# Per-batch matrices split as they leave PSUM and transposed by DMA instead of TensorE, on one core

### What does this kernel compute?

```python
x = x + _L0_xattn_ref(_layernorm(x), ctx_1024, ctx_1024, ...)
...
def proj(t):
    x = layer_norm(t, ln_g, ln_b) @ w_in.T          # 512 -> 8 heads x 128
...
dots = jnp.einsum('hqnd,hqmd->hqnm', f_q, f_k)
cosine_sim = dots / (qn[..., :, None] * kn[..., None, :])
q_ratio = 2.0 * jnp.minimum(q_var, 1.0) / (q_var + 1.0)
k_ratio = 2.0 * jnp.minimum(k_var, 1.0) / (k_var + 1.0)
var_component = jnp.einsum('hqn,hqm->hqnm', q_ratio, k_ratio)
cov_component = cosine_sim * decorr_scale           # one number per head
mixed = cw * cosine_sim + vw * cov_component + ww * var_component
out = jnp.einsum('hqnm,hqmd->hqnd', mixed, f_v)     # f_v is f_k here
...
out = out @ w_out.T + b_out
x = x + _L0_ffn_ref(_layernorm(x), ...)             # one routed 512x512 matrix
```

### What was edited?

A batch's matrix is no longer copied in f32. ScalarE writes its f16 high half `ah` (scaled by 2 S_M) straight from PSUM, VectorE its low half `al` from the same banks, and the six columns of sums are copied by themselves in six small activations, ahead of the high halves. SyncE transposes `ah` and, after ScalarE has halved it, `al`, each of 128 x 1024, by one DMA transpose each. GpSimd forms (ah^T - ah) and (al/2 + (al/2)^T) in two halves each, and VectorE makes of them the low part that is multiplied in place of `ml`; `ah` stands in place of `mh`. The transposes on TensorE and the sum on VectorE that read bank 7 are gone. The first outer product of a batch waits for VectorE's low halves of the batch before as well. `key_m_out` stands ahead of `key_normalise` in every ScalarE step, and `key_ratio` behind the new sums and `key_low` on GpSimd. The new low halves stand between `key_stats(T, 0)` and `key_stats(T, 1)` on VectorE. The same steps are done for the last batch between the output's first steps.

The diff, with unchanged context cut:

```diff
@@ -345,10 +346,9 @@
         cv.at = at_qs
-        cv.at = at_qs
         kx = cv.f16(H * MC).rearrange("p (h m) -> p h m", h=H)
-        mh = cv.f16(HD).rearrange("p (h d) -> p h d", h=H)
-        ml = cv.f16(HD).rearrange("p (h d) -> p h d", h=H)
+        ah = cv.f16(2 * HD).rearrange("p (b h d) -> p b h d", b=2, h=H)
+        ms = cv.f32(H * 6).rearrange("p (h k) -> p h k", k=6)
         assert cv.at <= at_qc
...
@@ -591,6 +598,19 @@
+                def key_high_turn(b):
+                    sp.wait_ge(k_ah, len(MM) * b + len(MM))
+                    wait(sp, k_u, 2 * b)
+                    sp.dma_start_transpose(out=ahT.rearrange("p (h d) -> p h d", h=H),
+                                           in_=ah[:, b % 2].rearrange("p h d -> p (h d)")).then_inc(k_aht, 16)
+                def key_low_turn(b):
+                    sp.wait_ge(k_alh, b + 1)
+                    wait(sp, k_sl, 2 * b)
+                    sp.dma_start_transpose(out=alT.rearrange("p (h d) -> p h d", h=H), in_=al).then_inc(k_alt, 16)
                 def key_step(T):
@@ -612,9 +632,17 @@
                         query_hat_turn(QT - 1)
+                    for b in ended(T - 6):
+                        key_high_turn(b)
+                    for b in ended(T - 7):
+                        key_low_turn(b)
                 over_tiles_of_keys(key_step)
...
                     key_turn(T)
+                    for b in ended(T - 4):
+                        key_high_turn(b)
+                    for b in ended(T - 5):
+                        key_low_turn(b)
@@ -635,6 +663,9 @@
                         sp.dma_start(rs[part * FR:part * FR + FR, g, :], rows_of[src, half, :]).then_inc(ld_rs[stack_of(g)], 16)
+                key_high_turn(NB - 1)
+                key_low_turn(NB - 1)
@@ -723,15 +754,20 @@
                     dst = ksum[:, :, one(b), :].rearrange("p h a k -> p h (a k)")
-                    nc.gpsimd.tensor_tensor(dst, msb[:, :, 0:2], msb[:, :, RC:RC + 2], ALU.add).then_inc(k_sum, 1)
+                    nc.gpsimd.tensor_tensor(dst, ms[:, :, 0:2], ms[:, :, 2:4], ALU.add).then_inc(k_sum, 1)
                     pool.wait_ge(k_sum, 2 * b + 1)
-                    nc.gpsimd.tensor_tensor(dst, dst, msb[:, :, RC + 2:MC], ALU.add).then_inc(k_sum, 1)
-                def key_m_low(b, g):
-                    hs = slice(g * HH, g * HH + HH)
-                    pool.wait_ge(k_mh, 2 * b + g + 1)
-                    nc.gpsimd.tensor_tensor(ml[:, hs, :], msb[:, hs, 2:RC], mh[:, hs, :], ALU.subtract).then_inc(k_ml, 1)
+                    nc.gpsimd.tensor_tensor(dst, dst, ms[:, :, 4:6], ALU.add).then_inc(k_sum, 1)
+                def key_turned_less_high(b, g):
+                    pool.wait_ge(k_aht, 16 * b + 16)
+                    nc.gpsimd.tensor_tensor(half_of(ahT, g), half_of(ahT, g), half_of(ah[:, b % 2].rearrange("p h d -> p (h d)"), g),
+                                            ALU.subtract).then_inc(k_d1, 1)
+                def key_lows(b, g):
+                    pool.wait_ge(k_alt, 16 * b + 16)
+                    nc.gpsimd.tensor_tensor(half_of(alT, g), half_of(alT, g), half_of(al, g), ALU.add).then_inc(k_d2, 1)
@@ -832,19 +868,22 @@
                         key_half_high(T - 1)
-                        key_ratio(T - 1)
                     else:
...
                         query_ratio(QT - 1, LASTQ)
+                    for g in range(2):
+                        for b in ended(T - 4):
+                            key_turned_less_high(b, g)
+                        for b in ended(T - 5):
+                            key_lows(b, g)
                     if there(T + 2):
...
                         query_hat_low(QT - 1, LASTQ)
+                    if there(T - 1):
+                        key_ratio(T - 1)
                     for b in ended(T - 4):
                         key_sum_out(b)
-                    for g in range(2):
-                        for b in ended(T - 5 - g):
-                            key_m_low(b, g)
                     if T in (NKT - 4, NKT - 3):
@@ -877,8 +916,9 @@
                         pool.wait_ge(x_wol, H)
-                        key_m_low(NB - 1, 0)
-                        key_m_low(NB - 1, 1)
+                        for g in range(2):
+                            key_turned_less_high(NB - 1, g)
+                            key_lows(NB - 1, g)
                 over_out_tiles(out_step)
@@ -948,6 +988,7 @@
                         wait(pe, k_mev, b)
+                        wait(pe, k_al, len(MM) * b)
                     if T == 0:
@@ -960,35 +1001,23 @@
-                def key_turn_m(b, g):
-                    pe.wait_ge(k_mev, b + 1)
-                    if g == 0:
-                        wait(pe, k_uel, 2 * b)
-                        if b == 0:
-                            pe.wait_ge(corr_dve, LESS_COLUMNS[1])
-                    else:
-                        pe.wait_ge(k_sym, 2 * b + 1)
-                    for n in range(HH):
-                        last = nc.tensor.transpose(UU[:, n * D:n * D + D], msb[:, g * HH + n, 2:RC], ident[:, :])
-                    last.then_inc(k_turned, 1)
                 def key_apply(b, g):
-                    pe.wait_ge(k_ml, 2 * b + g + 1)
+                    pe.wait_ge(k_sl, 2 * b + g + 1)
                     if b == 0:
...
                         pe.wait_ge(q_ht[1], hats_turned(QT - 2))
+                        pe.wait_ge(corr_dve, LESS_COLUMNS[1])
                     if g == 0:
-                        pe.wait_ge(k_sym, 2 * b + 2)
+                        wait(pe, k_uel, 2 * b)
                     elif b < NB - 2:
...
                         h, dst = g * HH + n, products_of(b, g)[:, n * NQ:n * NQ + NQ]
-                        nc.tensor.matmul(dst, mh[:, h, :], qh[:, h, at], start=(n == 0), stop=False, skip_group_check=True)
-                        nc.tensor.matmul(dst, mh[:, h, :], ql[:, h, at], start=False, stop=False, skip_group_check=True)
-                        last = nc.tensor.matmul(dst, ml[:, h, :], qh[:, h, at], start=False, stop=(n == HH - 1), skip_group_check=True)
+                        nc.tensor.matmul(dst, ah[:, b % 2, h, :], qh[:, h, at], start=(n == 0), stop=False, skip_group_check=True)
+                        nc.tensor.matmul(dst, ah[:, b % 2, h, :], ql[:, h, at], start=False, stop=False, skip_group_check=True)
+                        last = nc.tensor.matmul(dst, ahT[:, h * D:h * D + D], qh[:, h, at], start=False, stop=(n == HH - 1), skip_group_check=True)
                     last.then_inc(k_u, 1)
@@ -1133,8 +1162,6 @@
                     for g in range(2):
-                        for b in ended(T - 3 - g):
-                            key_turn_m(b, g)
                         for b in ended(T - 6 - g):
@@ -1162,7 +1189,6 @@
                 rank_product(0, range(HH, H)).then_inc(x_rb, 1)
-                key_turn_m(NB - 1, 0)
                 pe.wait_ge(net_dve, FEAT_READY)
@@ -1171,11 +1197,11 @@
                 nc.tensor.transpose(N_H1T, h1[0:H, :], ident[0:H, 0:H]).then_inc(net_pe, 1)
+                pe.wait_ge(k_al, len(MM) * NB)
                 out_turn_ratios(0, 0, groups_of(0))
...
                 rank_product(1, range(3, 5))
-                key_turn_m(NB - 1, 1)
                 pe.wait_ge(net_dve, DIAG_READY)
@@ -1329,19 +1355,25 @@
                     act.wait_ge(k_m, products[last_of[b]] - (len(pieces[last_of[b]]) - 1))
-                    wait(act, k_ml, 2 * b)
+                    wait(act, k_u, 2 * b - 2)
+                    for g, bank in enumerate(MM):
+                        hs = heads_of(g)
+                        high = bank[:, 0:(hs.stop - hs.start) * MC].rearrange("p (h m) -> p h m", m=MC)[:, :, 2:RC]
+                        nc.scalar.activation(ah[:, b % 2, hs, :], high, ACT.Copy, scale=S_A).then_inc(k_ah, 1)
+                def key_half_low(b):
+                    act.wait_ge(k_al, len(MM) * b + len(MM))
+                    nc.scalar.activation(al, al, ACT.Copy, scale=0.5).then_inc(k_alh, 1)
+                def key_sums_out(b):
+                    act.wait_ge(k_m, products[last_of[b]] - (len(pieces[last_of[b]]) - 1))
                     wait(act, k_sum, 2 * b)
                     for g, bank in enumerate(MM):
-                        hs = slice(g * MB, min(g * MB + MB, H))
-                        w = (hs.stop - hs.start) * MC
-                        last = nc.scalar.activation(msb[:, hs, :], bank[:, 0:w].rearrange("p (h m) -> p h m", m=MC), ACT.Copy, scale=S_M)
+                        hs = heads_of(g)
+                        sums = bank[:, 0:(hs.stop - hs.start) * MC].rearrange("p (h m) -> p h m", m=MC)
+                        nc.scalar.activation(ms[:, hs, 0:2], sums[:, :, 0:2], ACT.Copy, scale=S_M)
+                        last = nc.scalar.activation(ms[:, hs, 2:6], sums[:, :, RC:MC], ACT.Copy, scale=S_M)
                     last.then_inc(k_mev, 1)
-                def key_m_high(b, g):
-                    hs = slice(g * HH, g * HH + HH)
```

(69 more changed lines are left out.)

### Where does the old version spend its time?

The page is one execution under the profiler, slowest core; times in us unless marked ns, Lnnn a source line. Parts: engine busy times, 40 slices in busy tenths (PEclk is TensorE's granted clock), DMA queues, the critical chain, the costliest instruction groups (busy, mean ns, idle before and its releaser), DMA issues.

```text
span 1629.6 us, 38402 instructions
## 1 busy us (share of the span) xinstructions
PE 1591.4 (98%) x10831; PEld 881.3 (54%) x10831; DVE 1338.4 (82%) x5428; ACT 1213.6 (74%) x3463; POOL 1140.6 (70%) x3057
## 2 busy tenths in 40 slices
PE   5999999999999999999999999999999999999999
PEld 2554445555555555555555555555555555544444
DVE  8998988898888988888888889888888888744444
ACT  6888877787888888888888888888888888522222
POOL 6889768777777877877777777778777778522221
PEclk9999999999999999999999999999999999999999
DMA  5887843333333333333333333333333332033333
GB/s 188 174 170 149 146 98 73 82 81 79 79 82 79 88 80 79 82 82 82 82 79 83 81 79 85 82 79 88 79 79 81 82 86 63 22 100 100 96 98 97
DMA packets 344866, 150.56 MB, mean 92 GB/s; under 512 B 308322, under 2 KB 309245, under 8 KB 344656
## 3 DMA queue, kind: packets, MB, share of 16 engines
q1 hardware_dynamic: 340908, 141.30, 38.8%
q10 hardware_dynamic: 3748, 6.82, 1.1%
HBM read 67.16 MB, written 6.55 MB: 45 GB/s over the span
## 4 chain that ended last, share of the span: by engine, by line
PE 82%; POOL 8%; issue 5%; DVE 3%; ACT 1%; DMA 1%; SPq 0%; POOLq 0%; DVEq 0%; ACTq 0%
PE bank L234 21%; PE bank L235 21%; PE bank L236 21%; PE bank L957 6%; PE bank L959 5%; PE bank L973 2%; POOL scratch L676 1%; PE bank L1006 1%; PE bank L1015 1%; PE bank L1007 1%; POOL acc_q L660 1%; DVE hb L248 1%; POOL scratch L665 1%; PE bank L989 1%; PE bank L991 1%
## 5 line engine op out<-in xcount | busy, mean ns | idle before, releaser
L234 PE MATMUL bank<-wh,scratch 128*128 128x512 f16 (+1 forms) x1656 | 628.1, 379 | 14.3 <-DMA scratch<-scratch 6.5
L235 PE MATMUL bank<-wl,scratch 128*128 128x512 f16 (+1 forms) x1656 | 627.6, 379 | 0.0
L236 PE MATMUL bank<-wh,scratch 128*128 128x512 f16 (+1 forms) x1656 | 627.6, 379 | 0.0
L1314 ACT ACTIVATE scratch<-bank,rc 128x128 f16<-128x128 f32 (+2 forms) x1456 | 395.1, 382 | 66.5 <-DVE rc L1655 44.3
L1665 DVE SCALAR_TENSOR_TENSOR scratch<-bank,rc,scratch 128x128 f16<-128x128 f32 (+2 forms) x1456 | 389.5, 341 | 41.1 <-ACT scratch L1314 41.1
L248 DVE BATCH_NORM_STATS2 hb<-bank 128x6 f32<-128x128 f32 (+1 forms) x1656 | 345.5, 278 | 10.4 <-PE bank L236 8.3
L236 PEld LDWEIGHTS bank<-wh,scratch 128*128 128x128 f16 (+1 forms) x1656 | 165.1, 100 | 192.5 <-issue 0.3
L234 PEld LDWEIGHTS bank<-wh,scratch 128*128 128x128 f16 (+1 forms) x1656 | 164.9, 100 | 174.6 <-DMA scratch<-scratch 17.3
L235 PEld LDWEIGHTS bank<-wl,scratch 128*128 128x128 f16 (+1 forms) x1656 | 165.2, 100 | 151.0 <-issue 0.5
L689 POOL TENSOR_TENSOR scratch<-xh,scratch 128x512 f16<-128x512 f32 (+1 forms) x182 | 210.2, 1155 | 22.6 <-ACT scratch L1290 22.6
L957 PE MATMUL bank<-scratch 128*128 128x132 f16 (+3 forms) x1616 | 204.5, 220 | 3.3 <-POOL scratch L711 2.1
(11 more groups left out here) (275 smaller groups left out, 2690.7 us busy)
## 6 DMA issues: line engine op xcount, KB each, us to landing
scratch<-in_ctx_dram SPq DMA_DIRECT2D x181, 256.0 KB, 2.9
scratch<-in_x_dram SPq DMA_DIRECT2D x50, 256.0 KB, 2.9
scratch<-scratch SPq DMA_TRANSPOSE x462, 2.4
out_dram<-scratch ACTq DMA_DIRECT2D x25, 256.0 KB, 2.3
qu<-in_L_xattn_w_in_dram SPq DMA_DIRECT2D x4, 512.0 KB, 7.6
qu<-in_L_xattn_w_out_dram SPq DMA_DIRECT2D x1, 2048.0 KB, 11.2
qu<-in_L_ffn_W_dram SPq DMA_DIRECT2D x1, 1024.0 KB
qu<-scratch SPq DMA_TRANSPOSE x50, 3.4
```

Source lines behind the costliest of these rows:

```text
L234: nc.tensor.matmul(bank[0:n, :], hi, w_hi, start=start, stop=False, skip_group_check=True)
L235: nc.tensor.matmul(bank[0:n, :], hi, w_lo, start=False, stop=False, skip_group_check=True)
L236: return nc.tensor.matmul(bank[0:n, :], lo, w_hi, start=False, stop=stop, skip_group_check=True)
L1314: last = nc.scalar.activation(kh[0:n, k, h, 2:RC], bank[0:n, n_h * D:n_h * D + D], ACT.Copy, scale=rc[0:n, k, h:h + 1])
```

### How long did it take before?

| | |
|---|---|
| median of 3 executions | 1632.96 us (1631.65 to 1637.66) |
| profiled execution, its own time | 1631.35 us |
| span of the profile | 1629.6 us |
| TensorE matmuls busy | 1591.4 us (98%) |
| VectorE busy | 1338.4 us (82%) |
| ScalarE busy | 1213.6 us (74%) |
| GpSimd busy | 1140.6 us (70%) |
| granted TensorE clock | 1.0 of full speed |
| DMA, one queue | 340908 packets, 38.8% of 16 engines |
| chain that ended last | PE 82%, POOL 8%, issue 5%, DVE 3% |

### What was expected?

TensorE was taken to bound the kernel from 250 to 1420 us. From 1633 us, 28 us of transposes were taken off and 6 us of waits added: 1611 us, between 1602 and 1634.

### Did it help?

Change in run time: +9.9%.

| | before | after |
|---|---|---|
| median | 1634.38 us (1631.65 to 1637.66, 4 runs) | 1796.41 us (1794.21 to 1800.0, 4 runs) |
| span of the profile | 1629.6 us | 1794.7 us |
| TensorE matmuls busy | 1591.4 us | 1615.3 us (90%) |
| granted TensorE clock | 1.0 | 0.982 |

The ratio of the changed kernel to the one before is 1.0993, 95% interval 1.0968 to 1.1017: 162 us slower. The time comes from the tiles of the context. Their last outer product began at 1404.5 us before and at 1567.6 us after; what follows takes 225 and 227 us.

What follows compares the result with a forecast made beforehand.

Steps and rivals of the forecast that it cites:

- TensorE loses its transposes, 28 us of the path: On TensorE, eight transposes leave the path in each batch, 0.88 us a batch, 28 us over 32 batches.
- the forecast 1605: Whole kernel: time in us if TensorE lost its transposes and nothing else moved, 1633 - 28.
- GpSimd trades two operations for four, +2 us a batch, and it fits: On GpSimd, four operations of about 1.04 us replace two, +2 us a batch, beside TensorE's path and fitting there.
- 6 us for the whole kernel: Where bursts of two batches meet, some work comes back as waits, charged at 0.2 us a batch.
- VectorE's low halves end 1 us before the next batch's outer product needs the banks: ScalarE's copies and VectorE's low halves end near 815.5 us, the next batch's outer product starts near 816.5: about 1 us slack.
- VectorE's two sums take about 0.6 us each: On VectorE, two added sums of about 0.6 us, within about +1.5 us a batch, 48 us in all.
- The strongest other way: VectorE's late low halves and statistics make TensorE wait 1.3 us a batch: 42 us back, about 1647 us; chance of slower 0.12.

### Why was the prediction wrong?

The main cause of the 162 us is the work that the change gives to GpSimd in bursts, four sums of 512 columns in each batch, ahead of operands that TensorE waits for. With only these sums cut to 8 columns (most of the matrices' low part left out) the kernel took 1669.2 instead of 1796.4 us, 127 us less. The cut takes 122 us of work from GpSimd, so nearly all of the sums' length was on the path. It also takes away more than the change had added, as the kernel before had two operations of 1.12 us in each batch in their place.

1. *TensorE loses its transposes, 28 us of the path.* They are gone from TensorE, but other losses took their place in the time. With the sums of GpSimd and of VectorE cut short and the ratio in its old place the kernel took 1632.4 us, the time of before, and not the forecast 1605. In that profile TensorE's busy time is 13.6 us less than before (1577.8 against 1591.4), its idle time 15 us more (53.0 against 38.2), and its mean granted clock 0.997, which accounts for at most 5 us. The largest part of the added waits is for the DMA transposes of the rows (14.2 against 6.5 us). Whether the two added DMA transposes, ScalarE's copies and halving or VectorE's three low halves cause the loss was not told apart, and this stays open.

2. *GpSimd trades two operations for four, +2 us a batch, and it fits.* This step failed. The prediction took the mean over the batch, 905 of 1170 us busy, and charged GpSimd nothing; the only waits in its sum are 6 us for the whole kernel, and what came back against 1605 us is 191 us. It also sized the sums at 1.04 us each, by another operation; they took 1.15. They come as 2.27 and 2.26 us in two successive steps of GpSimd, which works in order, and tiles take some 6 us, of which a step without sums already filled 5.66: the step with them took 7.92 us. Behind them stand the low half of a later tile and, in the changed kernel, the ratio (a small per-row variance term that goes into a tile's outer product). With the ratio back ahead of the sums, TensorE's wait only moved from the ratio (136 to 4 us) to the DMA transpose of the low half (7 to 102 us). With the sums behind the low half as well, VectorE waited 46.7 us for the last sum and the kernel took 1762.5 us, more than the 1742.3 us before that move. In the kernel before, 72 us of work added to GpSimd (its two low halves computed twice, so four operations a batch) cost only 27 us, where nothing of the kind stood behind it. There VectorE also had less to do (1337.8 us busy, against 1417.7 with the ratio back); how much of the difference is due to the place and how much to that was not measured.

3. *The ratio's move was not in the sum at all.* Alone in the kernel before it costs 6 us (1641.5 us), with short sums 15 us (1669.2 against 1654.3), and with whole sums 54 us (1796.4 against 1742.3). Behind the sums, the ratio comes too late for the outer product, and TensorE waited 1.18 and 2.10 us in the two steps of one burst. It also came late in the step ahead of that burst: there GpSimd waited 2.29 us for ScalarE's high half before it made the low half and the ratio, and TensorE then waited 1.12 us. That fits a loop (late ratio, late projection, late statistics, late high half, late ratio), which the waits suggest and no run isolates. In all, TensorE waited 135.8 us for the ratio in 107 places.

4. *VectorE's low halves end 1 us before the next batch's outer product needs the banks.* This step held: TensorE waited 0.2 us for them between 250 and 1420 us. That test is weak, as TensorE was late for other reasons, but with the ratio back and short sums on GpSimd, at 1654.3 us, it waited 2.9 us. The halves took 0.54 us where 0.5 were forecast.

5. *VectorE's two sums take about 0.6 us each.* Mis-sized: 0.68 us beside a free GpSimd, and up to 1.55 us beside one of its operations. Cut short they gave back 18 us with whole GpSimd sums (1742.3 to 1723.9) and 22 us with short ones (1654.3 to 1632.4).

6. *The strongest other way* was late low halves and statistics on VectorE, which would bring 42 us back. The sign was that, the mechanism was another, and what came back, 191 us, was four and a half times as much.

The steps back from 1796.4 us are thus: the ratio back, 54 us; GpSimd's sums short, 88 us; VectorE's sums short, 22 us; and then the kernel is as fast as before. The order of undoing matters: sums first gives 127 and 15 us. Sums spread over four steps of GpSimd, one in each, were not tried.

The granted clock is not the main cause. After, its mean was 0.982, so 3.6% of the span went at the level of 1.2 GHz; that costs at most 0.018 x 1794.7 = 32 us, if TensorE had bounded all the time. In the one stretch looked at it fell right behind a stall: TensorE waited 2.10 us for the ratio until 837.02 us, and from 837.6 to 840.8 us the granted clock was 0.5, against 1.0 from 830 to 837 us. With the sums behind the low half it was 0.995 in the profile, and the kernel still took 1762.5 us.

### What carries over to other kernels?

Work moved off a full engine has to be placed in the step of the engine that takes it: compare the step's length with its own busy time in that step, and look at what stands behind the new instruction on that engine and who waits for it. A mean busy share over a batch hides both. And price a small move of order that puts an operand of the bounding engine behind work that waits on a later tile: here it cost 6 us alone and 54 us together with the bursts.

### What did the runs show of the hardware?

Here an operation of VectorE that reads two tensors in SBUF and one of GpSimd beside it seem not to have run at once. VectorE's sum in the kernel with the ratio back (min/median/max ns), and in the one with the ratio back and short GpSimd sums:

```profile
L1728 DVE SCALAR_TENSOR_TENSOR scratch<-scratch x64: 677/1126/1552, 278.5 to 1540.6; 128x512 f16<-128x512 f16 x64
```

```profile
L1728 DVE SCALAR_TENSOR_TENSOR scratch<-scratch x64: 656/678/1519, 275.0 to 1451.5; 128x512 f16<-128x512 f16 x64
```

In the timeline with the ratio back, the sum began at 892.85 us, the pair on GpSimd ended at 893.85, and the sum was through at 894.40; GpSimd's low half, begun at 893.81, took 1.60 instead of 1.15 us. So each seems to have waited for the other's whole instruction. The Trainium skill, "SBUF — State Buffer", section "SBUF: two separate sides", says that VectorE and GpSimd share one pair of ports that an instruction holds to its end, and that VectorE needs it, against a GpSimd operation that reads SBUF, when it has two inputs in SBUF. These durations agree with it. The sum that the kernel before had there read one input from PSUM, and all 64 of it took between 0.63 and 0.68 us.

The two transposes of 128 x 1024 that the change adds to SyncE's queue landed in the kernel of 1632.4 us a median of 3.2 and 3.1 us after their issue, those of the rows' high and low halves (128 x 512) 2.4 and 2.5 us.
